# One program instead of two for an attention stage and an expert stage, with the last batches' chains beside the first expert blocks

### What does this kernel compute?

```python
x = layernorm(x + attention(x))          # x: (16, 512, 128)
logits = x @ gate_w + gate_b             # (8192, 8)
probs = softmax(logits)
top_w, top_idx = top_k(probs, 2)
top_w = top_w / sum(top_w)
h = silu(x @ w1[e]) * (x @ w3[e])        # for the two experts e of each row
x = layernorm(x + sum(top_w * (h @ w2[e])))
```

### What was edited?

Both stages become one program: each engine runs its attention part and goes on with its expert part, without a barrier. Seven things go with it.

- Turn 17 is gone. Its jobs (for batches 14 and 15: two context transposes, turn, out, norm, and two pairs of xturn and gate) stand in steps -1 to 17 of the expert stage.
- `LATE` goes from 5 to 6: the first chunk is batches 0 to 9 (80 scatters, 87 blocks), routed one turn earlier; the second has 48 scatters and 55 blocks.
- w1 and w3 are loaded an expert a turn from turn 2 on and split into upper and lower parts in turn 16; w2 is loaded in turn 16.
- The second chunk's routing moves from steps -1 to 7 to steps 18 to 33, a stage a step.
- Routing has fewer operations: no softmax over all experts, one scan instead of eight.
- `ht_bank` has one buffer instead of two.
- Of the last six groups all twelve picks are issued at once, and ACT normalises them in place of DVE.

```diff
-FIRST_STEPS = 8
-ROUTING_STEPS = {-1: (0,), 0: (1, 2), 1: (3, 4), 2: (5, 6), 3: (7, 8), 4: (9,), 5: (10,), 6: (11, 12), 7: (13, 14)}
-TILES_STEP, RANKS_STEP = 4, 6
+FIRST_STEPS = 34
+LAST_JOBS = {-1: ("xturn", -3), 1: ("gate", -3), 3: ("ctx0", -2), 5: ("ctx1", -2), 7: ("turn", -2), 9: ("out", -2),
+             14: ("xturn", -2), 16: ("gate", -2)}
+LAST_MOMENTS, LAST_SCALE, LAST_NORM = 11, 12, 13
+FIRST_ROUTING = 18
+ROUTING_STEPS = {FIRST_ROUTING: (0,)} | {FIRST_ROUTING + 1 + n: (n,) for n in range(1, 15) if n != 8}
+TILES_STEP, RANKS_STEP, SECOND_SCATTER = FIRST_ROUTING + 9, FIRST_ROUTING + 11, FIRST_ROUTING + 15
...
-SCATTERS = ((2, 1), (2, 1), (2, 1), (1, 1), (1, 1))
-UPPER_STEPS = {(0, 12 + n): (2 * n, 2 * n + 1) for n in range(4)} | {(1, n): (8 + n,) for n in range(8)}
-LOWER_STEPS = {(0, 14 + n): (2 * n, 2 * n + 1) for n in range(2)} | {(1, n): (4 + n,) for n in range(12)}
+SCATTERS = (2, 1, 1, 1)
+W1_TURN, W3_TURN = 2, 4
...
-LATE = 5
+LATE = 6
+ROUTING_TURN = -LATE + 2
...
-    for c in range(-1, B + 2):
+    for c in range(-1, B + 1):
         body(Turn(0, c, B))
...
-            for e in range(E):
-                scan = v.tensor_tensor_scan(ends_t[:, e, :], self.ones_row[:, 0:n], sums[:, e, :], 0.0, ALU.mult, ALU.add)
-                link(scan)
+            link(v.tensor_tensor_scan(self.tile_end[:, 0:E * n], self.in_expert[c][:], self.tile_sum[:, 0:E * n], 0.0, ALU.mult, ALU.add))
...
+            if W1_TURN <= t.c < W1_TURN + E:
+                routing.load_w1(sp, t.c - W1_TURN)
+            if W3_TURN + IN_REST <= t.c < W3_TURN + E:
+                routing.load_w3(sp, t.c - W3_TURN)
...
+            if t.c == B:
+                sp.wait_ge(s_ready[2], HALF * B)
+                for e in range(E):
+                    sp.wait_ge(t_ready[0], H * (B - 1) + GROUP + e)
+                    routing.load_w2(sp, routing.w2, e)
+                return
...
+                if (t.c, s) == (B, LAG):
+                    act.wait_ge(c_ready, NG * B - 1)
+                    for n in range(E):
+                        routing.upper_w3(act, n)
...
+    def wait_contexts(eng):
+        eng.wait_ge(c_ready, NG * B)
...
-    ht_bank = [bank(f"ht_bank{p}") for p in range(2)]
+    ht_bank = bank("ht_bank")
...
+        last.wait_contexts(sp)
...
-            for g in tail[:2]:
-                pick(g // 2, g % 2)
-            for g in tail:
-                if g + 2 in tail:
-                    pick((g + 2) // 2, g % 2)
-                store(g // 2, g % 2)
+        for n, g in enumerate(tail):
+            for k in range(TOP_K):
+                sp.dma_start(tail_picks[n][:, k, :, :],
+                             y_rows[bass.ds(g * CG * P + (1 + k * routing.second), CG * P), :].rearrange("(n p) d -> p n d", p=P),
+                             ).then_inc(tail_picked[n], 16)
+        for g in tail:
+            store(g // 2, g % 2)
...
+        for g in tail:
+            p, n = g % 2, g - tail[0] + 1
+            act.wait_ge(summed, g + 1)
+            act.wait_ge(shift_made, n)
+            act.wait_ge(final_made, CG * g)
+            act.wait_ge(stored[p], 16 * (g // 2))
+            for i in range(CG):
+                act.activation(final[p][:, i, :], total_sum[p][:, i, :], ACT.Identity, scale=rstd[p][:, i:i + 1],
+                               bias=shift[p][:, i:i + 1]).then_inc(final_made, 1)
```

More of the change, by code:

```diff
@@ L3 @@
 from contextlib import ExitStack
+from dataclasses import dataclass
+from typing import Callable
 import concourse.bass as bass
@@ new lines, in normalise, with keep_context @@
+    def normalise(act, t):
+        b = t.batch(-2)
+        act.wait_ge(shift_made, b + 1)
+        for n in range(NT):
+            act.activation(x1_now[:, n, :], res[:, n, :], ACT.Identity, scale=rstd[:, n:n + 1],
+                           bias=shift[:, n:n + 1]).then_inc(normed, 1)
+    def keep_context(act, t, k, g):
+        act.wait_ge(c_ready, NG * t.batch(k) + g + 1)
+        if g == 1 and t.has(-3):
+            act.wait_ge(m_taken, t.before().misc_count("ctx1"))
+        act.activation(ctx_t[t.parity(k)][:, g // 2, :], c_bank[:], ACT.Copy).then_inc(c_taken, 1)
@@ new lines, in last_scalar, with scalar, exps, body @@
+    def last_scalar(act, c):
+        if c == -1:
+            keep_context(act, last, -2, NG - 1)
+        elif c == LAST_NORM:
+            normalise(act, last)
+        name, t = last_job(c - 1)
+        if name in ("turn", "xturn"):
+            act_misc(act, t, name, -2)
+    def scalar(act):
+        def exps(t, kk, h):
+            b = t.batch(kk)
+            diagonal, long, _ = probs_of(h // GROUP, h % GROUP, 1)
+            if not t.steady and t.c + kk == 0 and h == GROUP:
+                act.wait_ge(routing.zeroed, 16 * routing.N_ZERO)
+            if h % GROUP == 0 and (t.steady or NG * (t.c + kk) + h // GROUP >= 2):
+                act.wait_ge(c_ready, NG * b + h // GROUP - 1)
+            act.wait_ge(t_ready[0], H * b + h + 1)
+            act.activation(diagonal, t_bank[0][:], ACT.Exp, scale=SCALE).then_inc(t_taken[0], 1)
+            act.wait_ge(t_ready[1], H * b + h + 1)
+            act.activation(long, t_bank[1][:], ACT.Exp, scale=SCALE).then_inc(t_taken[1], 1)
+            if h % PAIR == 1:
+                _, _, short = probs_of(h // GROUP, h % GROUP - 1, PAIR)
+                act.wait_ge(t_ready[2], HALF * b + h // PAIR + 1)
+                act.activation(short, t_bank[2][:], ACT.Exp, scale=SCALE).then_inc(t_taken[2], 1)
+        def body(t):
+            for s in range(H):
+                if s == 4 and t.has(None):
+                    routing.exponentials(act, 0)
+                if (t.c, s) == (B, LAG):
+                    act.wait_ge(c_ready, NG * B - 1)
+                    for n in range(E):
+                        routing.upper_w3(act, n)
+                for name, k in ACT_PLACES.get(s, ()):
+                    if t.has(k) and not (t.c == B and name == "xturn"):
+                        act_misc(act, t, name, k)
+                kk = 0 if s >= LAG else -1
+                if t.has(kk):
+                    exps(t, kk, (s - LAG) % H)
+        act.wait_ge(first_consts_loaded, 16 * len(FIRST_CONSTS))
+        turns(act, B, body)
@@ new lines, in moments, with beside @@
+    def moments(dve, t):
+        b = t.batch(-2)
+        if t.has(-3):
+            dve.wait_ge(shift_made, b)
+        for n in range(NT):
+            dve.wait_ge(stats_made, NT * b + n + 1)
+            dve.nop(nofuse=True)
+            nc.vector.bn_aggr(mean_var[:, n, :], stats[:, n, :]).then_inc(mean_made, 1)
+    def beside(dve, t, s, place):
+        for name, k in DVE_PLACES.get((s, place), ()):
+            if t.has(k) and not (t.c == B and name == "gate"):
+                dve_misc(dve, t, name, k)
@@ L1168, in steps, with experts @@
         body(Step(0, c, n, late))
-def experts(nc, ctx, x1, arena, probs, routing, out):
+def experts(nc, ctx, own, x1, routing, w2, space, tail_space, last, out):
     def sb(name, shape, dt=F32):
-        return ctx.enter_context(nc.sbuf_tensor(name, shape, dt))
+        return own.enter_context(nc.sbuf_tensor(name, shape, dt))
     def sem(name):
@@ L1182, in experts @@
     x_slots, y_rows, w_offset = routing.x_slots, routing.y_rows, routing.w_offset
-    w1 = [half[:, 0:E * FF].bitcast(F32R) for half in (probs, arena)]
-    w3 = [half[:, E * FF:2 * E * FF].bitcast(F32R) for half in (probs, arena)]
-    w2 = arena[:, 2 * E * FF:3 * E * FF]
-    ident = sb("identity", [P, P])
+    w1 = [half.bitcast(F32R) for half in routing.w1]
+    w3 = [half.bitcast(F32R) for half in routing.w3]
+    ident, minus_half, minus_one = last.ident, last.minus_half, last.minus_one
     x_in = [sb(f"x_in{p}", [P, XC]) for p in range(2)]
@@ L1246, in experts @@
     rstd_made = sem("rstd_made2")
+    mean_negated = sem("mean_negated2")
+    shift_made = sem("shift_made2")
     final_made = sem("final_made")
@@ new lines, in experts, with sync, store, pick @@
+    tail_picks = [tail_space[:, n * TOP_K * CG * D:(n + 1) * TOP_K * CG * D].rearrange("p (k c d) -> p k c d", k=TOP_K, c=CG)
+                  for n in range(len(tail))]
+    tail_picked = [sem(f"tail_picked{n}") for n in range(len(tail))]
+    def sync(sp):
+        out_g = out.rearrange("(g n p) d -> g p n d", n=CG, p=P)
+        def store(j, p):
+            sp.wait_ge(final_made, (j * 2 + (p + 1)) * CG)
+            sp.dma_start(out_g[j * 2 + p], final[p][:]).then_inc(stored[p], 16)
+        def pick(j, p):
+            g = j * 2 + p
+            if not is_number(j, 0):
+                sp.wait_ge(summed, g - 1)
+                sp.nop(nofuse=True)
+            for k in range(TOP_K):
+                sp.dma_start(picks[p][:, k, :, :],
+                             y_rows[bass.ds(g * CG * P + (1 + k * routing.second), CG * P), :].rearrange("(n p) d -> p n d", p=P),
+                             ).then_inc(picked[p], 16)
+        def beside(j, n):
+            p, part = n // (PERIOD // 2), n % (PERIOD // 2)
+            if part == 0:
```

(192 more changed lines are left out.)

1553 lines of the change are left out of this document (721 added, 832 removed).

### What did one profiled run look like?

One profiled execution on the slowest core, in us unless ns is written; L12 is line 12 of the kernel. 1 busy time (PEld: TensorE's weight loads), 2 busy tenths in 40 slices (PEclk: granted clock), 3 DMA queues, 4 the chain that ended last, 5 costly groups with the idle time before them and its releaser, 6 DMA issues. The chain is left out here.

```text
span 1187.5 us, 33720 instructions
## 1 busy us (share of the span) xinstructions
PE 1004.0 (85%) x10838; PEld 713.3 (60%) x10961; DVE 848.0 (71%) x2718; ACT 698.7 (59%) x1452; POOL 533.5 (45%) x548
## 2 busy tenths in 40 slices
PE   2878988999889999866988943999999999999960
PEld 1445555555555555533555532799999999988850
DVE  5778888888888888898767143855555555798736
ACT  1177777777787777754666442555555556555530
POOL 1134444434444444425788672466643333344422
PEclk9989999999999999987889555999999999999995
DMA  4923332233432233304144241122221111344224
GB/s 108 356 77 95 101 109 73 67 92 101 110 89 70 81 102 101 103 17 113 50 120 121 106 126 41 50 71 71 71 57 49 45 49 47 107 138 121 75 71 124
DMA packets 103327, 109.08 MB, mean 92 GB/s; under 512 B 15441, under 2 KB 84305, under 8 KB 103217
## 3 DMA queue, kind: packets, MB, share of 16 engines
q1 hardware_dynamic: 93616, 88.86, 26.3%
q0 software_dynamic: 8640, 17.97, 4.6%
q10 hardware_dynamic: 960, 0.79, 0.2%
HBM read 58.25 MB, written 44.33 MB: 86 GB/s over the span
## 5 line engine op out<-in xcount | busy, mean ns | idle before, releaser
L849 ACT ACTIVATE probs<-t_bank 128x512 f32<-128x512 f32 x256 | 153.0, 597 | 163.2 <-PE t_bank L706 109.1
L963 DVE TENSOR_REDUCE partial_max<-s_bank 128x4 f32<-128x512 f32 x256 | 176.5, 689 | 99.4 <-PE s_bank L712 97.7
L1345 POOL DMA_INDIRECT y_rows<-y_out,y_row x142 | 138.6, 976 | 195.2 <-ACT y_out L1468 187.7
L629 POOL TENSOR_SCALAR_AFFINE_SELECT probs<-probs 128x1024 f32<-128x1024 f32 x128 | 139.5, 1095 | 181.3 <-ACT probs L849 180.7
L706 PE MATMUL t_bank<-arena 51*128 51x128 bf16 (+2 forms) x1792 | 211.0, 252 | 0.4 <-ACT probs L849 0.2
L768 PE MATMUL c_bank<-probs,v_aug 128*32 128x128 f32 (+2 forms) x3584 | 192.9, 343 | 5.0 <-POOL probs L629 4.9
L971 DVE TENSOR_REDUCE partial_max<-s_bank 128x4 f32<-128x512 f32 x256 | 174.3, 681 | 0.0
L1519 PEld LDWEIGHTS y_bank<-arena,h_t 128*128 128x128 f32 x1136 | 147.4, 191 | 17.8 <-issue 6.4
L1468 ACT ACTIVATE y_out<-y_bank,y_weight 128x128 f32<-128x128 f32 x142 | 52.2, 367 | 173.1 <-PE y_bank L1519 169.5
L852 ACT ACTIVATE probs<-t_bank 128x512 f32<-128x512 f32 x256 | 152.6, 596 | 0.0
L1519 PE MATMUL y_bank<-arena,h_t 128*128 x1136 | 150.6, 275 | 2.3 <-ACT h_t L1474 1.5
(11 more groups left out here) (167 smaller groups left out, 1795.3 us busy)
## 6 DMA issues: line engine op xcount, KB each, us to landing
parts<-part SPq DMA_DIRECT2D x96, 128.0 KB, 2.4
arena<-parts SPq DMA_DIRECT2D x128, 96.0 KB
x_in<-x_slots SPq DMA_DIRECT2D x142, 66.0 KB
x_slots<-probs SPq DMA_DIRECT2D x16, 528.0 KB, 6.1
arena<-parts SPq DMA_DIRECT2D x128, 64.0 KB
picks<-y_rows SPq DMA_DIRECT2D x32, 256.0 KB
x_t<-in_x_t SPq DMA_DIRECT2D x16, 256.0 KB, 2.9
arena<-parts SPq DMA_DIRECT2D x128, 32.0 KB
```

Source lines behind the costliest of these rows:

```text
L629: pool.affine_select(out=blocks, in_=blocks, compare_op=ALU.is_ge, fill=0.0, base=0, pattern=[[0, PAIR * NT], [1, P]], channel_multiplier= ...
L849: act.activation(diagonal, t_bank[0][:], ACT.Exp, scale=SCALE).then_inc(t_taken[0], 1)
L963: nc.vector.tensor_reduce(partial_max[:, half, at, DIAG_CELL::CELLS], s_bank[0][:].rearrange("p (n c) -> p n c", n=NT), AX.X, ALU.max).the ...
L1345: pool.indirect_dma_start(out=y_rows, out_offset=bass.IndirectOffsetOnAxis(ap=y_row[:, t.block(-3):t.block(-3) + 1], axis=0), in_=y_out[t. ...
```

### How long did it take before?

| what | value |
| --- | --- |
| median of 3 runs | 1181.49 us |
| the profiled execution: its own time, its span | 1189.56 us, 1187.5 us |
| PE busy | 1004.0 us, 85% |
| DVE busy | 848.0 us, 71% |
| ACT busy | 698.7 us, 59% |
| POOL busy | 533.5 us, 45% |
| scatters of rows (`x_slots<-x,slot`) | 128, mean 982 ns |
| DMA moved | 109.08 MB, mean 92 GB/s |

### Did it help?

New time over old: 0.9566, so faster.

The changed kernel takes 1131.82 us (median of 4 runs, 1127.2 to 1133.52) against 1181.99 us before; the ratio is 0.9566, with a 95% interval of 0.9541 to 0.9591. That is 50 us off, where 43 were forecast.

The account below looks back on a forecast made before the run. The prediction placed the gain where TensorE is nearly idle between the stages, and took TensorE as the limit in the blocks' steps. 36 + 3 - 5 + 3 + 2 + 4 = 43 us off 1181.5 gave 1138 us, 8 in 10 between 1126 and 1150.

Parts of the forecast that it names:

- this term at 36 us: Between attention stage and first block: the first load leaves at about 694 us instead of 730.3, 36 us won.
- The jobs do not vanish: Expert stage: eight small jobs go into the blocks' steps, where TensorE is the limit; 5 us given back.
- The second chunk's routing, spread over steps 18 to 33: Expert stage: spreading the second routing over steps with spare VectorE time gives 3 us.
- The two terms together: Expert stage: 5 us given back for eight small jobs among the blocks, 3 us won by spreading the second routing.
- the attention stage's end and its routing, forecast 3 + 2 us: Attention stage: contexts no longer waiting for normalised batch 14 give 3 us, the shorter routing 2 us.
- The forecast's 3 us: End of attention stage: TensorE's contexts no longer wait for the normalised batch 14, 3 us won.
- Scatters fit by slot 12 of turn 16: Turn 16: 80 scatters instead of 88, begun a turn earlier, fit by slot 12 at five in four slots.
- GpSimd's scatters pace this turn: Turn 16: a faster clock there would win more, but GpSimd's scatters pace that turn too; no size given.
- The tail, forecast 4 us: Last six groups: picks taken at once and ScalarE normalising, 24 us instead of 28, 4 us won.

### Why was the prediction right, and which terms were mis-sized?

The kernel took 1131.8 us where 1138 were forecast, inside the stated range of 1126 to 1150. The main cause of the measured 50 us is that the 37 us between the last context product (693.6 us) and the first load of a block (730.3 us) are gone: in the changed kernel both stand at 673.9 us. The forecast had this term at 36 us, for the reason that held: the last batch's small jobs, the scatters and the barrier no longer stand between the two. What the forecast left out is that the last products themselves wait for a mask that GpSimd makes behind its last scatters.

**What held those 37 us.** Two things side by side, GpSimd's scatters (the last at 721.9 us) and the chain of the last batch's small jobs (its last product at 716.7 us), and 7.5 us of the end of a program behind them. With the first chunk back at 88 scatters, routed one turn later, the first load left at 708.5 us instead of 673.9 and the kernel took 1158.1 us, 26 over the changed one. With the last batches' jobs run through ahead of the first block, the first load left at 696.7 us and the kernel took 1144.0 us, 12 over. With only the barrier put back the load left at 681.8 us and the kernel took 1135.8 us, 4 over. The gates overlap, so the three do not add up to a sum: with the scatters late the chain hides behind them, and with the chain ahead of the blocks the early scatters are worth only what is left.

**The jobs do not vanish.** The forecast charged 5 us for the eight small jobs among the blocks. Beside the blocks they cost 6.3 us in the traces (4.4 between the first and the last gating product, 1.9 ahead of the first), against 22.8 us in one piece. TensorE is the limit of those steps (busy 20.0 of the 20 us from 694), so its own share of the jobs is paid; the waits between them are now filled with a block's products. In one piece TensorE was busy for 10.2 of 23.7 us only, and at half speed (granted clock 0.51), where beside the blocks it is at full speed.

**The second chunk's routing, spread over steps 18 to 33.** Forecast 3 us won. The block stage takes 406.0 us from the first to the last gating product (the product silu(x @ w1) * (x @ w3), one a block, on VectorE) before and after, and 401.6 us without the jobs in it. So 4.4 us were won there, by the spreading together with the smaller changes to the blocks, such as the single `ht_bank` and the split into 87 and 55 blocks, which no run took apart. The two terms together were forecast as -2 us; the traces show -1.9, or -1.4 against the kernel before, which itself needed 0.5 us more than the 6.3 from its first load to its first gating product.

**Mis-sized: the attention stage's end and its routing, forecast 3 + 2 us.** These are the terms of the sum that were too small. The last context product comes 19.7 us earlier in the traces. The medians do not confirm all of that: the traced execution of before is 8 us above its median and that of after 5 us below. If the other parts are as the traces have them (36.7, -1.4 and 7.2 us), the medians' 50 us leave about 8 for this one, an estimate.

The routing turn is limited by VectorE, so what was taken off VectorE there (47.7 to 42.6 us of work) comes off the turn (52.3 to 46.5 us); the forecast counted less than half of the saving. With the old routing operations alone put back the kernel took 1136.1 us, 4 over the changed one (6 between the traces, 8 by the ratios).

Turn 16, the last of the attention stage, is 11.5 us shorter in the traces. Its last mask ends 44.9 us into the turn before and 38.1 after, and from there to the last context product it is 6.4 us before and 1.7 after. The forecast's 3 us was the wait of TensorE for the normalised rows of batch 14 ahead of its last products: it stood at 3.3 us and is gone, but those products now wait 3.9 us for the mask. GpSimd's timelines add up to the 6.8 us between the masks: with nine masks in both, it had one scatter more before (21 against 20, 1.3 us), its part of batch 14's norm (about 2 us, now behind the masks) and 5.8 us idle for that norm's statistics, against 2.3 us that its scatters in sum took longer after. No run put this order back alone.

The 4 MB of weight loads that left the turn are not the reason: put back into the changed kernel, they cost nothing (1127.3 us). In that run TensorE was at half speed until 672 us, and the first load left at 674.4 against 673.9, so in the changed kernel's order the clock does not set the end of the turn. Its part in the kernel before stays open: there it fell 5 us into the turn and TensorE worked almost without a gap (37.2 of 37.6 us) at half speed until 685 us.

**Scatters fit by slot 12 of turn 16.** The forecast had the 80 scatters of the first chunk done before the last contexts. Right, by a narrow margin: the last leaves at 669.5 us and the mask behind it ends at 672.1, and the last context products waited 3.9 us for that mask. The forecast said that GpSimd's scatters pace this turn; it did not say that the first load would so come to wait for GpSimd through the mask.

**The tail, forecast 4 us.** From the first pick to the last write of `final` it is 28.7 us before and 25.9 us after, 2.8 us won where 4 were counted; the six groups start 3.2 us apart, with VectorE waiting 0.8 us twice for ScalarE to release a buffer. But behind the last write the span ends 4.4 us sooner (7.2 us before, 2.8 after). That part was not forecast. A drain of GpSimd that the changed kernel has ahead of the six groups, where GpSimd waits anyway, may be part of it (5.1 us in the trace of a kernel without it), but the kernel without it took 1131.4 us, so the timed runs neither confirm nor exclude it.

### What carries over to other kernels?

The stretch between two stages in which nearly every engine was idle was worth its full length here (37 us), but only with all of its gates gone together: list the last thing that each engine does before the next stage starts, and move each of them. A serial chain of small jobs cost about a quarter of its length here (6.3 of 22.8 us) once its jobs were set two or more steps apart into a stage whose TensorE is busy. Where one engine is busy nine tenths of a turn, count what is taken off it in full, and ask next which engine becomes the gate: here it was GpSimd, at 1.26 us a scatter.

### What did the runs show of the hardware?

GpSimd's and VectorE's instructions grew longer where they ran side by side while VectorE split the weights. In the kernel after, the eight casts of 128x512 take 0.42 us at the median and one takes 3.2 us. VectorE's timeline has it at 650.96:

```profile
650.96 3.23 DVE L271 CAST arena<-arena 128x512 fp32r<-128x512 f32 x1
```

and GpSimd's shows a scatter, an addition and a mask back to back over it, the last of them done 0.3 us before the cast:

```profile
650.60 0.96 POOL L322 DMA_INDIRECT x_slots<-x,slot  x1 [0.30 <-issue]
651.59 1.28 POOL L724 TENSOR_TENSOR res<-res,o_bias 128x512 f32<-128x512 f32 x1
652.81 1.09 POOL L760 TENSOR_SCALAR_AFFINE_SELECT probs<-probs 128x1024 f32<-128x1024 f32 x1
```

The scatters suffer too: 0.96 us at best, and 1.49 at worst beside VectorE's subtractions of the weights' halves. The summary of their line over 640 to 672 us (shortest, median and longest in ns):

```profile
L322 POOL DMA_INDIRECT x_slots<-x,slot x17: 957/978/1485, 640.2 to 669.5; - x17
```

The Trainium skill, in SBUF — State Buffer under "Who interferes with whom", says that a cast of VectorE in a two-port mode and a GpSimd operation take the shared ports for a whole instruction and that the other fully blocks meanwhile. The trace agrees for this one cast (3.2 us against 0.42); the other seven took 0.41 to 0.61 us, also where a scatter ran beside them, as at 642.08, so a scatter alone did not hold a cast up. For the subtractions, which that section has as clashing with GpSimd's reads, a scatter grew from 0.96 to 1.49 us here, and in the kernel before to 1.50 at 697.35 us beside the same work; no run took that apart. With GpSimd the gate of this turn, the weights' split is not as free as VectorE's idle time suggests.

The end of a program and the start of the next one cost GpSimd 7.5 us before the change, from the end of its last scatter (721.87 + 0.96 us) to its next instruction, and 6.9 us with the barrier put back, from its last instruction (674.9 us), which stood 4.1 us behind its last scatter. Whether pending transfers are a part of that no run shows.

TensorE's clock falls to half speed in turn 16 in four of the traces: at 648 us in the kernel before, 642 after, 636 with the first chunk as large as before and 648 with the load put back. It comes back at 685, 659, 667 and 672 us. Shortly ahead of the fall TensorE had stood idle once, for 2.3, 0.4, 0.4 and 1.4 us; through the half-speed stretch it worked almost without a gap. In the two kernels with the same first chunk and no other change to this turn but the load (659 and 672 us) the first load stays within 0.5 us.
